# A graph network on one core: the first layer's projection and table before the sort, 48 groups' rows gathered during it

### What is the reference?

```python
h = (x @ W).reshape(n, HEADS, CH)
a_src = jnp.einsum('nhc,hc->nh', h, att_src)
a_dst = jnp.einsum('nhc,hc->nh', h, att_dst)
e = jax.nn.leaky_relu(a_src[src] + a_dst[dst], NEG_SLOPE)
m = jax.ops.segment_max(e, dst, num_segments=n)
e = jnp.exp(e - m[dst])
s = jax.ops.segment_sum(e, dst, num_segments=n)
out = jax.ops.segment_sum(h[src] * (e / (s[dst] + 1e-16))[:, :, None], dst, num_segments=n)
```

### Which lines change?

The projection block now stands between set-up and sort, with the helpers that it needs (they move with it unchanged). In it VectorE no longer makes a_dst, and the product for a_src goes to `x_inner`, since `tmp` holds the destinations. During the sort, GpSimd gathers the rows of groups 0 to 47 (EARLY), SyncE keeps them in `gathered_rows`, and ScalarE copies their a_src values to a new tile `early_src`, which takes the place of `sums_space`, free at that time. In the maximum pass the groups are worked in another order: 8 cycles of 26 turns, of which 6 are early groups (turns 0, 4, 8, 13, 17 and 21) and 20 are gathered there. VectorE's and GpSimd's loops now hold a whole cycle. TensorE's and ScalarE's code is as before. After the sort a block reloads `stage` from the table and makes a_dst.

```diff
+        EARLY, CYCLES = 48, 8
+        EARLY_TURN, GATHERED_TURN, SEQUENCE = EARLY // CYCLES, (NG - EARLY) // CYCLES, NG // CYCLES
+        early_src = sums_space[:, 0:EARLY * G * H].rearrange("p (g t h) -> p g t h", g=EARLY, t=G)
...
+        with nc.Block() as block:
+            w0 = COLS["l0"](params0, "W")
+            project(block, x_outer, w0)
...
+                take_products(dve, stage, lambda o, i, b: dve.tensor_copy(o, i))
+                then(dve.tensor_tensor(x_inner[:, :, :], whole(stage), over_blocks(COLS["l0"](params0, "att_src")), ALU.mult))
+                then(dve.tensor_reduce(out=stage[:, :, D:D + H], in_=x_inner[:, :, :].rearrange("p b (h c) -> p b h c", h=H),
+                                       op=ALU.add, axis=AX.X))
+                dve.sem_inc(s_ready, 1)
+        stage_end()
...
@@ the sort, SyncE
+                def early_indices(g, u):
+                    sp.dma_start(idx_buf[:, u, :], of_group(src_idx, g)).then_inc(s_early_idx[u], 16)
+                def keep_early(i, u, more):
+                    sp.wait_ge(s_rows[u], (i + 1) * (16 * G))
+                    sp.dma_start(of_group(spill, i * U + u), rows_buf[:, u, :, :].rearrange("p t w -> p (t w)")).then_inc(s_early_kept[u], 16)
+                    sp.wait_ge(s_early_kept[u], (i + 1) * 16)
+                    if more:
+                        early_indices(i * U + (u + U), u)
+                for u in range(U):
+                    early_indices(u, u)
                 sp.wait_ge(s_hot_t, 1)
                 sp.dma_start(strip_min, span_i[0:NS, 0, 0:1]).then_inc(s_store, 16)
...
+                with sp.Fori(0, EARLY // U - 1) as i:
+                    for u in range(U):
+                        keep_early(i, u, True)
+                for u in range(U):
+                    keep_early(EARLY // U - 1, u, False)
@@ the sort, ScalarE
                 for s in range(NS):
                     act.dma_start(records[s * P * ROWS:(s + 1) * P * ROWS, :].rearrange("(p c) n -> p (c n)", p=P),
                                   blank.rearrange("p c n -> p (c n)")).then_inc(s_spill[0], 16)
+                act.sem_inc(s_early_src, U)
+                with act.Fori(0, EARLY // U) as i:
+                    for u in range(U):
+                        act.wait_ge(s_rows[u], (i + 1) * (16 * G))
+                        act.activation(early_src[:, bass.ds(i * U + u, 1), :, :].rearrange("p o t h -> p (o t) h"),
+                                       rows_buf[:, u, :, D:D + H], ACT.Copy).then_inc(s_early_src, 1)
+                act.wait_ge(s_early_src, U + EARLY)
                 act.wait_ge(s_spill[0], 16 * NS)
@@ the sort, GpSimd
                 pool.wait_ge(s_pool, 7)
+                with pool.Fori(0, EARLY // U) as i:
+                    for u in range(U):
+                        pool.wait_ge(s_early_idx[u], (i + 1) * 16)
+                        pool.wait_ge(s_early_src, i * U + (u + 1))
+                        pool.sem_inc(s_turn, 1)
+                        for t in range(G):
+                            pool.indirect_dma_start(
+                                out=rows_buf[:, u, t, :], out_offset=None, in_=table0,
+                                in_offset=bass.IndirectOffsetOnAxis(ap=idx_buf[:, u, t:t + 1], axis=0),
+                            ).then_inc(s_rows[u], 16)
@@ max_pass, GpSimd (f counts the 20 gathered groups of a cycle)
-                gather(pool, table0, lambda u, t: rows_buf[:, u, t, :],
-                       lambda e, g, i, u: e.wait_ge(s_split, g * 5 + 5))
+                def group_rows(i, f):
+                    u = f % U
+                    pool.wait_ge(s_idx[u], i * (GATHERED_TURN // U) * 16 + (f // U + 1) * 16)
+                    if f >= U:
+                        pool.wait_ge(s_split, turn_of(i, GATHERED_PLACES[f - U]).n * 5 + (5 * U + 5))
...
+                with pool.Fori(1, CYCLES) as i:
+                    for f in range(GATHERED_TURN):
+                        group_rows(i, f)
@@ max_pass, VectorE
+                    if w.early:
+                        a_src = early_src[:, bass.ds(w.group, 1), :, :].rearrange("p o t h -> p (o t) h")
+                    else:
+                        a_src = rows_buf[:, w.u, :, D:D + H]
                     if n == 0:
-                        dve.wait_ge(s_rows[u], (i + 1) * (16 * G))
-                        dve.wait_ge(s_tr, g + 1)
+                        if not w.early:
+                            dve.wait_ge(s_rows[w.u], w.round * (16 * G))
+                        dve.wait_ge(s_tr, w.n + 1)
...
+                with dve.Fori(0, CYCLES - 1) as i:
+                    for pos in range(SEQUENCE):
+                        body(i, pos, 2)
+                for pos in range(SEQUENCE):
+                    body(CYCLES - 1, pos, SEQUENCE - 1 - pos)
@@ behind the sort
+                sp.dma_start(stage[:, :, :], rows_of(table0)).then_inc(s_load, 16)
...
+                dve.wait_ge(s_load, 16)
+                then(dve.tensor_tensor(tmp[:, :, :], whole(stage), over_blocks(COLS["l0"](params0, "att_dst")), ALU.mult))
+                then(dve.tensor_reduce(out=dst_rows[:, :, 0:H], in_=tmp[:, :, :].rearrange("p b (h c) -> p b h c", h=H),
+                                       op=ALU.add, axis=AX.X))
                 then(dve.tensor_copy(head_max[:, :, :], stage[:, :, D:D + H]))
                 then(dve.memset(window[:, :], 0.0))
```

More of the change, by code:

```diff
@@ L369, in build @@
         s_taken = sem("s_taken")
+        s_early_idx = [sem(f"s_early_idx{u}") for u in range(U)]
+        s_early_kept = [sem(f"s_early_kept{u}") for u in range(U)]
+        s_early_src = sem("s_early_src")
         numbers = [s.num for s in semaphores]
@@ L475, in build, with each_chunk_pair, bring_chunks, _ @@
         stage_end()
+        def each_chunk_pair(engine, body):
+            with engine.Fori(0, L.chunks // 2) as i:
+                body(i)
+        def bring_chunks(block, x, summed=False, clear=False):
+            @block.gpsimd
+            def _(pool):
+                def body(i):
+                    if summed:
+                        pool.wait_ge(s_ln_sum, i * 2 + 2)
+                    for slot in range(2):
+                        c = i * 2 + slot
+                        pool.wait_ge(s_chunk_t, c + 1)
+                        pool.sem_inc(s_turn, 1)
+                        pool.tensor_copy(node_x[:, slot, :, :], x[:, bass.ds(c * C, C), :]).then_inc(s_chunk_x, 1)
+                each_chunk_pair(pool, body)
+                if clear:
+                    pool.memset(acc[:, :, :], 0.0).then_inc(s_pool, 1)
+                    pool.wait_ge(s_pool, 1)
@@ new lines, in project, with _, body @@
+        def project(block, x, w, summed=False, clear=False):
+            bring_chunks(block, x, summed, clear)
+            @block.tensor
+            def _(pe):
+                pe.sem_inc(s_chunk_t, 2)
+                pe.sem_inc(s_chunk_m, 2)
+                pe.wait_ge(s_load, 16)
+                def body(i):
+                    for slot in range(2):
+                        transpose_chunk(pe, i * 2 + slot, slot)
+                    for slot in range(2):
+                        c = i * 2 + slot
+                        pe.wait_ge(s_chunk_tc, c + 3)
+                        pe.wait_ge(s_chunk_o, c + 1)
+                        for j in range(C // 2):
+                            ins = pe.matmul(bank[4 + slot][:, j * 2 * D:(j + 1) * 2 * D], node_t[:, slot, j, :],
+                                            w, start=True, stop=True)
+                        ins.then_inc(s_chunk_m, 1)
+                each_chunk_pair(pe, body)
@@ L1460, in transposed_bank, with turn_of @@
             return bank[4 + slot][0:3 * G * H, 0:P // 2].bitcast(BF16)
+        EARLY_PLACES = [SEQUENCE * e // EARLY_TURN for e in range(EARLY_TURN)]
+        GATHERED_PLACES = [n for n in range(SEQUENCE) if n not in EARLY_PLACES]
+        Turn = namedtuple("Turn", "n group early u round")
+        def turn_of(i, pos):
+            i, pos = i + pos // SEQUENCE, pos % SEQUENCE
+            n = i * SEQUENCE + pos
+            if pos in EARLY_PLACES:
+                return Turn(n, i * EARLY_TURN + EARLY_PLACES.index(pos), True, None, None)
+            f = GATHERED_PLACES.index(pos)
+            return Turn(n, i * GATHERED_TURN + (EARLY + f), False, f % U, i * (GATHERED_TURN // U) + (f // U + 1))
         def max_pass(block):
@@ L1545, in take_maximum @@
                         op0=ALU.add, op1=ALU.max).then_inc(s_acc, 1)
[L1547 to L1557 removed]
+                for n in range(2):
+                    w = turn_of(0, n)
+                    masks(w.group, n)
+                    for k in range(5):
+                        split(w, n, k)
```

235 lines of the change are left out of this document (95 added, 140 removed).

### What does the profiler show before the change?

One profiled execution on the slowest core, in us unless ns is written; L12 is line 12 of the kernel. 1 busy time (PEld: TensorE's weight loads), 2 busy tenths in 40 slices (PEclk: granted clock), 3 DMA queues, 4 the chain that ended last, 5 costly groups with the idle time before them and its releaser, 6 DMA issues. The chain is left out here.

```text
span 14763.1 us, 394431 instructions
## 1 busy us (share of the span) xinstructions
PE 11299.0 (77%) x124067; PEld 10168.6 (69%) x124067; DVE 9782.0 (66%) x18585; ACT 5832.6 (40%) x11169; POOL 9919.2 (67%) x10022
## 2 busy tenths in 40 slices
PE   0366666689566787878699979979997998899585
PEld 0244444588555787878588868868886887888485
DVE  8777777567798323232477777777777777777524
ACT  0000000122266555555355445544444554455354
POOL 0377777677496675757377767767776776777474
PEclk9877777555567999999899989999998999999798
DMA  3122222222177565656444434434443443444363
GB/s 115 33 56 56 56 56 56 56 78 80 58 247 252 186 201 161 201 166 198 112 130 131 120 91 131 131 78 134 131 127 86 131 130 86 129 131 130 107 203 116
DMA packets 1281251, 1800.75 MB, mean 122 GB/s; under 512 B 558054, under 2 KB 817510, under 8 KB 1279974
## 3 DMA queue, kind: packets, MB, share of 16 engines
q1 hardware_dynamic: 978113, 1423.30, 30.6%
q0 software_dynamic: 296960, 327.11, 10.0%
q10 hardware_dynamic: 5040, 35.13, 0.6%
HBM read 1475.83 MB, written 308.76 MB: 121 GB/s over the span
## 5 line engine op out<-in xcount | busy, mean ns | idle before, releaser
L1181 POOL DMA_INDIRECT rows_buf<-feature_table,idx_buf x4320 | 4529.1, 1048 | 1388.4 <-issue 1101.2
L881 POOL DMA_INDIRECT rows_buf<-feature_parts,idx_buf x2176 | 2058.9, 946 | 944.2 <-issue 362.8
L920 ACT ACTIVATE sums_space<-banks 128x384 bf16<-128x384 f32 x3920 | 1661.5, 450 | 1268.3 <-PE banks L937 1245.3
L937 PE MATMUL banks<-table_parts,tmp 128*128 128x192 bf16 x13720 | 1786.0, 247 | 372.9 <-DMA tmp<-one_hots 372.3
L735 POOL DMA_INDIRECT rows_buf<-attention_table,idx_buf x1664 | 1574.8, 946 | 554.2 <-issue 554.2
L1271 PE MATMUL banks<-attr_buf,params 128*128 128x256 f32 x5660 | 1587.6, 404 | 300.1 <-DMA attr_buf<-cell_attr 167.3
L950 PE MATMUL banks<-sums_space,tmp 128*128 128x192 bf16 x13720 | 1781.7, 247 | 0.0
L1233 ACT ACTIVATE sums_space<-onehot 128x448 bf16<-128x448 f32 (+1 forms) x1415 | 845.1, 597 | 2361.6 <-DVE onehot L1369 995.9
L1283 PEld LDWEIGHTS banks<-params,hidden 128*128 128x128 f32 x11320 | 1519.5, 195 | 195.1 <-issue 8.2
L1283 PE MATMUL banks<-params,hidden 128*128 128x128 f32 x11320 | 1521.7, 278 | 0.0
L937 PEld LDWEIGHTS banks<-table_parts,tmp 128*128 128x128 fp8e4 x13720 | 1196.0, 98 | 398.8 <-issue 396.5
(11 more groups left out here) (395 smaller groups left out, 20166.5 us busy)
## 6 DMA issues: line engine op xcount, KB each, us to landing
tmp<-one_hots SPq DMA_DIRECT2D x1855, 448.0 KB
attr_buf<-cell_attr SPq DMA_DIRECT2D x875, 128.0 KB
one_hots<-tmp SPq DMA_DIRECT2D x245, 448.0 KB
attr_buf<-attr SPq DMA_DIRECT2D x653, 128.0 KB, 2.2
rows_buf<-feature_table,idx_buf POOLq DMA_INDIRECT x4320
gathered_rows<-rows_buf SPq DMA_DIRECT2D x208, 272.0 KB, 2.1
rows_buf<-gathered_rows SPq DMA_DIRECT2D x208, 272.0 KB
rows_buf<-feature_parts,idx_buf POOLq DMA_INDIRECT x2176
```

Of the source, the lines that this page charges most:

```text
L881: pool.indirect_dma_start(out=far_rows[:, u, t, :], out_offset=None, in_=table3, in_offset=bass.IndirectOffsetOnAxis(ap=idx_buf[:, u, t:t ...
L920: act.activation(cell_rows[:, q, 0:width], bank[q][:, 0:width], ACT.Copy).then_inc(s_cells_sb, 1)
L937: ins = pe.matmul(bank[q][:, j % 2 * 3 * D:(j % 2 + 1) * 3 * D], src_cells[:, k, j, side * P:(side + 1) * P], table_parts[:, 2 * (k * CELL ...
L1181: pool.indirect_dma_start(out=edge_rows[:, u, t, :], out_offset=None, in_=table, in_offset=bass.IndirectOffsetOnAxis(ap=idx_buf[:, u, t:t ...
```

### What were the times without the change?

| | us |
|---|---|
| median of three runs | 14754.5 (14753.59 to 14761.05) |
| the profiled execution, its own time | 14765.12 |
| its span, first to last instruction | 14763.1 |
| set-up | 0 to 35.8 |
| sort | 35.8 to 496.5 |
| projection | 496.5 to 583.1 |
| maximum pass | 583.1 to 2684.6 |

### Faster or slower?

Change in run time: -0.51%.

| | before | after |
|---|---|---|
| median of five runs on one chip, us | 14757.92 | 14682.67 |
| the profiled execution, its own time | 14765.12 | 14677.61 |
| sort | 459.6 | 699.8 |
| reload of the table, att_dst sums | in the projection | 35.7 |
| maximum pass | 2103.4 | 1767.7 |

The changed kernel takes 0.9949 of the time before, 95% interval 0.9936 to 0.9963: 75 us or 0.5% faster. "All else" is the execution's time without the three stages; the projection is in it, 87.7 us before and after.

A forecast was written before the change was run, and what follows sets the result against it. GpSimd's gathers were taken to bound the maximum pass, with the VectorE-TensorE loop next. Maximum pass -324, sort +145, projection and reload +40 gave -139 us: 14615 us beside the median, range 14490 to 14705.

The forecast's parts named there:

- Maximum pass: Maximum pass: bound passes from GpSimd to the VectorE-TensorE loop at 8.4 us a group, 1777 us, so -324 us.
- The branch pauses: Maximum pass: VectorE's longer loop pauses 2.68 us at each of seven branches, 19 us counted in full.
- the wait for TensorE is the price of the clock: Maximum pass: VectorE's 1.27 us a group wait comes from TensorE's time at 1.2 GHz; 0.4 us taken off.
- Sort, start of the gathers: Sort: the first gather waits for ScalarE's 35 blank-record stores, near 104 us after the stage's first DMA.
- The cover left: Sort: 354 us between the end of ScalarE's stores and VectorE's end, for 480 us of gathers.
- Sort, price of a gather: Sort: 1.303 us each beside VectorE, so 272 gathers fit and 112 follow, 140 us; stage +145 us.
- the sort is nearest to that: Sort: likened to the hybrid layers' VectorE products of two SBUF operands, giving 1.303 us a gather.
- the tail: Sort's end: some 4 us for the last landing and last spill store, and 1 for the first call.
- The rule weighed against it: Sort: VectorE with two SBUF inputs and GpSimd reading SBUF block each other, second waits; sum some 165 us higher.
- Rival C: Sort: VectorE's scan and two products shut GpSimd out; stage +312 us, in all +28, 14782 us; chance 0.05.
- Rival A: Maximum pass: TensorE stays at 2.4 GHz, GpSimd bounds again at 1624 us, whole 14462; chance 0.13.
- Projection and reload: Block behind the sort: table load at 22.7 us, 14.7 of VectorE, 3 for issue and barrier; +40 us.

The follow-up runs named there:

- the fillers: Changed kernel plus six matmuls a group in the maximum pass whose result nobody reads: whole 14663.9 us, maximum pass 1620.1.
- the mask in PSUM: Changed kernel with the sort scan's constant first operand in PSUM as float32 and the scan cut in four: whole 14594.2 us, sort 601.6.
- 32 groups: Changed kernel with 32 early groups in 4 cycles of 52 turns, not 48 in 8 of 26: whole 14543.4 us, sort 537.4.
- scan twice: Changed kernel with each scan of the sort issued twice with the same operands: whole 14812.2 us, sort 776.7.
- portions with 32 groups: Changed kernel with early gather release, blank stores in twelve portions between ScalarE's early copies, and 32 early groups in four cycles: whole 14518.7 us.
- the stores in portions: Changed kernel with ScalarE releasing four groups first and issuing its 35 blank stores in twelve portions between early copies: whole 14673.0 us, sort 656.5.

### Why was the prediction right, and what was mis-sized?

The direction and the range held (14490 to 14705), the amount came to less: 139 us were forecast from one profiled execution to the other, 87.5 came. The range held in part by luck: the sort grew by 240 us, beyond the upper end of 180 that was given for it, and without 28 us that were not forecast (the last step below) the median of 14682.67 would be 14710, outside. Step by step:

- **Maximum pass, -324 forecast, -336 measured.** The pace is 8.43 us a group for 8.4; the bound passed from GpSimd to the loop of VectorE and TensorE as said, VectorE's wait for rows is all but gone (10.1 us in the whole pass), and the clock rose from 0.71 to 0.76. The branch pauses, 19 us in the sum, were 11.6 (L897, six of them). That the wait for TensorE is the price of the clock was argued in the prediction; the fillers show it.
- **Sort, start of the gathers, right.** The first came 104.8 us after the stage's first transfer (104 forecast), held by ScalarE's release. The cover left was 355 us for 354.
- **Sort, price of a gather, wrong.** The failed step is "the sort is nearest to that", which took 1.303 us from the hybrid layers and put 1.45 as the upper end. It measured 1.78, since a scan or comparison of VectorE's holds the gather that starts in it: 31 gathers lost 3.10 us each to a scan, 30 lost 0.2 to a comparison. So 199 gathers went under the sort and not 272, and 185 stuck out for 231 us instead of 112 for 140: 91 of the 95 us by which the stage was missed (+240 for +145); the rest is the tail, 10.4 us for 5. The rows taken as near had products and no scan; what a scan does could not be read from them, as the text said, but the range for this term should then have reached to a gather held for each scan's length. Some 30 scans of 3.5 us fall into the 354 us of cover; that leaves 249 us, 199 gathers at 1.249, and 185 behind them, 231 us: +236 with the 5 of the tail, from rows that were there.
- **The rule weighed against it.** The held gathers are what the Trainium skill's page "SBUF — State Buffer" tells in "Who interferes with whom": the second of two such instructions waits for the first. The trace agrees where a gather is second, for the scan (4.04 us for 0.94, ending 0.75 us after the scan) and for the comparison (1.14 us, ending 0.81 after it), and with one input in PSUM the hold is gone. It does not agree where VectorE is second: with the mask in PSUM 31 products start 0.07 to 0.16 us into a gather and take 1.00 us as ever. By the rule as the prediction reckoned it the sum would have been some 165 us higher than forecast; the sort, where it acts, came out 95 higher.
- **Rival C was right in kind and wrong in size.** It took GpSimd to be shut out for all 5.5 us of scan, product and comparison in a strip. What was lost is 3.3: a gather waits only from its own start on, and once let through it ends beside the next instruction, here the product. So the price stayed below the 2.2 us from which the rival decides.
- **Rival A's 1624 was right as a sum** (1620 with the clock at 0.97), but the changed kernel has no work for TensorE that would bring it about.
- **Projection and reload, +40 forecast.** 35.7, since the load took 18.2 us where the store's 22.7 was taken.
- **Not forecast: 28 us gained in all else.** In the first four hybrid passes VectorE spent some 2.9 us at each of ten loop branches; in the changed kernel the branch costs 0.3 us in these passes, and each is 5 to 8 us shorter (1198.5 to 1190.3 us for the first). The fifth, with its own code, kept the pauses and did not get shorter (1191.4 to 1195.5 us). Nothing was edited there. The other runs bear the branch out only in part: in the four kernels where it costs 2.8 to 3.0 us (before, 32 groups, scan twice, portions with 32 groups) these four passes average 1197.5 to 1201.5 us, in five where it costs 0.3 us 1194.2 to 1196.5, but with the stores in portions, where it costs 0.3 too, 1200.1 (the two kernels with the fillers' pause are left out). No run moved VectorE's code on purpose, and "all else" scatters by some 40 us, so the branch is a possible cause, not a shown one.

The steps as measured, -336 + 240 + 36 - 28 = -88 us, are the difference of the two profiled executions.

### What carries over to other kernels?

Work that is put beside another stage has to be priced instruction by instruction against what runs there: one long VectorE instruction with two SBUF inputs per strip made a gather's mean price 40% higher, and moving one constant input to PSUM took nearly all of that away. Moving more than the freed engine's slack is worth next to nothing: compare the next bound first (here 32 groups gave the maximum pass what 48 gave, within 12 us). And look for lost time in stages that weren't edited, for an edit moves the code behind it.

### What the chip showed unexpectedly

- A held gather costs GpSimd about 3.1 us per scan of 3.53 us and VectorE nothing. It is held from its start to the end of the VectorE instruction, and ends 0.75 us behind a scan and 0.8 to 1.0 us behind a comparison, beside the next instruction.
- A pause of up to 3.1 us in each turn of a large TensorE loop stands at a fixed record, comes and goes with the number of TensorE instructions ahead of the loop, and cost some 30 us a pass where it stood 27 or 91 records behind the loop's start. What the engine does in it, the trace does not show; that it is the loading of code is an inference from its coming and going with the code.
- More TensorE work made a stage faster: 1248 additional matmuls raised the granted clock from 0.76 to 0.97 and took 148 us off the pass.
